# Key pages by byte address, 56 of a tile's 64 page loads on SyncE, and the low parts of weights one slot behind the high parts

## The chip, the cores and the metric

One core of a Trainium2 chip. The time is that of one execution of the program on the chip in device microseconds (us), from the first to the last instruction and the little that lies around them. PE is TensorE, DVE VectorE, ACT ScalarE, POOL GpSimd and SP SyncE. SP computes nothing here: it waits, reads tables and issues DMAs.

## What is computed

Two residual layers, on an input of 64 batches of 32 positions and 512 values, in float32. The first and by far the larger is attention over a paged cache:

```python
q = rope(rmsnorm(x @ Wq.T)); k = rope(rmsnorm(x @ Wk.T)); v = x @ Wv.T       # HQ=32, HK=8 heads, D=128
kc = k_cache[block_table].reshape(B, 512, HK, D)                              # 16 pages of 32 keys per batch
vc = v_cache[block_table].reshape(B, 512, HK, D)
k_all, v_all = concat([kc, k]), concat([vc, v])                               # 544 keys
probs = softmax(where(valid, q . k_all * SCALE, -1e30))
x = x + (probs . v_all) @ Wo.T
```

The second is a small network per session (32 to 64 to 32, with a gelu) on the same array; it makes the tail of the program.

## The kernel before

**Tiles.** The 64 batches are cut into 16 tiles of four batches, so that a tile's rows are 4 x 32 = 128 partitions. The eight key heads are taken two at a time, in four passes over the 16 tiles; there are 64 tile steps, and each consists of eight units u = 0..7, one for a batch and one of the pass's two heads. In a unit PE multiplies queries with 544 keys (`pS`), DVE masks and takes the maximum, ACT takes the exponential, PE transposes it (`pPT`) and multiplies it with the values (`pO`). Beside that the tile projects the next tile's q, k and v (`pF`), in thirds with slots of their own in the eight units (`SLOTS`: "end", "squares", "normalise", "turn"), and the output projection of the tile before.

**Number format.** A float32 product is made from three products of high and low parts: `WH` and `WL` of a weight, `WOH` and `WOL` of an output weight, `KK`'s two halves of a key, `QTH` and `QTL` of a query. ACT makes a high part (`wh`, `woh`), and DVE or POOL subtracts it from the weight to make the low part (`wl`, `wol`). Key pages are split once at the start of their pass and put into the DRAM array `kd`, one page as 128 rows of 512 bytes (64 KB) for the pass's two heads; the pages of the next pass are split in chunks through `KIN` and `KOUT` during this one.

**Order.** It is written out by hand, one program for each engine, with semaphores between them; nothing is scheduled. `pairs()` runs tiles 0 and 1, then a loop over three passes, each with `rest()` (a loop `Fori` of six steps of two tiles, t = 2..13, at L195, then t = 14 and t = 15) and the next pass's tiles 0 and 1; the last pass's `rest()` follows. I call t = 14, 15, 0, 1 a boundary: there the next pass's weights are loaded and split, by twelve units of weights (k = 0..11) and eight output heads (h = 0..7), in the slots of `UNITS_OF` and `HEADS`, one list per unit u. `ON_POOL` and `ON_DVE` say which engine makes a low part. `STAGE`, `KIN`, `QU` are staging places, and SP may load the next unit into one only when the low part of the last one there has been made (`split`, `wo_split`).

**SP's program for a tile** (`tile` in the block of SP): the second to last two groups of the next keys for batch 3 (`keys`, first half, second half, with `TAB` and `XR`, the rotation table and the x of the next tiles, between them), the accumulator out (`acc_out`), `KIN` in even tiles or `kd<-KOUT` in odd ones, then the next tile's keys of batch 0 in two halves, the accumulator in, and batch 2. `keys` waits until the unit that read the old keys of that batch is past (`t_s`) and calls `load_k` (L340, L344): that reads page numbers from the SBUF table `PAGE` into registers, up to 16 in one read, and then issues a DMA for each page, whose address is worked out from the page's number by a register operation. Batch 1 is loaded by ACT (`act`, units 3 to 6, four loads each). So 48 page loads of a tile are SP's and 16 are ACT's. A DMA is issued in the order of its engine's program.

Of the kernel before, what the change touches and what calls it, by code (L numbers as in the profile page):

```python
# [7 lines left out]
F32, F32R = mybir.dt.float32, mybir.dt.float32r  # L8
I32, U32 = mybir.dt.int32, mybir.dt.uint32
ALU = mybir.AluOpType  # L10
# [44 lines left out]

SUB = PSIZE // BLK


def cond_resid_kernel(nc, x, xT, wqkv, wo, norm_w, kT, vc, pages, table, lens, lens_b, sess_c, sess_b, chan, seq,
                      w_sess, b_sess, w2, b2, cst, out):
    ctx = ExitStack()
    with ctx:
# [79 lines left out]
        def bank(name, shape):  # L144
# [14 lines left out]
        tabd = nc.dram_tensor("tabd", (NT, P, 4 * D), F32, kind="Internal").ap()  # L159
        kd = nc.dram_tensor("kd", ((NP * CHUNKS + 2) * CHUNK, P, 4 * S), F32, kind="Internal").ap()  # L160

# [13 lines left out]
            sem("v_" + n) for n in ("kl", "pn", "max", "norm", "otl", "rs", "ss", "var", "qn", "v"))  # L175
        v_qtl, v_xl, v_wl, v_wol, v_op, v_mask, v_idx, v_angle, v_tabs, v_own = (
            sem("v_" + n) for n in ("qtl", "xl", "wl", "wol", "op", "mask", "idx", "angle", "tabs", "own"))
        g_rstd, g_u, g_rope, g_new, g_kl, g_wl, g_wol = (
# [63 lines left out]
        ON_DVE = (0, 2, 4, 6, 8, 9, 11)  # L242
        HEADS = [[0, 1], [2], [3], [4], [5], [6], [7], []]
        STAGED = {0: 4, 1: 4, 2: 5, 3: 5, 4: 6, 5: 6, 9: 7, 10: 7}
# [25 lines left out]
        def landed(e, p, k):  # L270


            if k in STAGED:
                e.wait_ge(d_w[3], ((p - 1) * 7 + (STAGED[k] + 2)) * 16)
            elif k in (6, 7):
                e.wait_ge(d_w[0], (p + 2) * 16)
            else:
                e.wait_ge(d_w[2 if k == 8 else 1], (p + 1) * 16)
# [18 lines left out]
        def wo_split(e, p, hmax, step=None):  # L297


            e.wait_ge(v_wol, p * REP + (hmax // 2 + 1))  # L300
            if hmax:
                if step is not None:
                    e.sem_inc(step, 1)
                e.wait_ge(g_wol, p * REP + (hmax + 1) // 2)

# [60 lines left out]
        def _(sp):  # L366
# [65 lines left out]

            sp.wait_ge(d_page, 16)
            sp.wait_ge(d_kd, AHEAD * 16)
# [30 lines left out]
            def tile(p, T, t, par, ahead, nxt, c):  # L465
# [15 lines left out]
                if known(t) == 1:  # L481
                    wo_split(sp, p, 1, s_step)
                    sp.sem_inc(s_step, 1)
                    load_wo(p, 3)
                if ahead or nxt:
# [7 lines left out]
                if known(t) == 1:  # L493
                    wo_split(sp, p, 2, s_step)
                    sp.sem_inc(s_step, 1)
                    load_wo_kin(p, 5)
                keys(p, T, t, 3, NPP // 2, NPP)
                if known(T) == 1:
# [4 lines left out]
                if c is not None and par == 0:  # L503


                    if known(T) == 0:
                        sp.wait_ge(g_kl, AHEAD)
                    else:
                        sp.wait_ge(v_kl, c - AHEAD)
                        sp.sem_inc(s_step, 1)  # L510
                    if known(t) != 0:
                        wo_split(sp, p, 5, s_step)
                        sp.sem_inc(s_step, 1)
                    sp.dma_start(KIN[:, :], kT[bass.ds(c, 1)].rearrange("a d n -> d (a n)")).then_inc(d_kin[AHEAD - 1], 16)
# [21 lines left out]
                if known(T) != 0:  # L536
                    if known(T) != 1:
# [5 lines left out]
                if ahead == 1 and nxt:  # L543
                    for k in (2, 3):
                        split(sp, p + 1, k)
                        sp.sem_inc(s_step, 1)
                    load_units(sp, p + 1, 4, 2, STAGE[:, :, :], d_w[3])
# [13 lines left out]
                if ahead == 1 and nxt:  # L561

                    sp.wait_ge(g_rope, T * 3 + 6)
                    sp.sem_inc(s_step, 1)
                    load_units(sp, p + 1, 6, 2, AREAS[0], d_w[0])
                    load_units(sp, p + 1, 8, 1, place(8).unsqueeze(1), d_w[2])
# [34 lines left out]
        def _(pool):  # L601
# [89 lines left out]
            def tile(p, T, t, par, ahead, nxt, c):  # L691
                first = known(T) == 0
                for u in range(UN):
# [8 lines left out]
                    if not ahead and not nxt:  # L702
                        if u == 0:

                            pool.wait_ge(f_idx, 1)
                            pool.wait_ge(t_qt, T * 3 + 3)
                        session_weights(range(u, u + 1) if u < 4 else range(2 * u - 4, 2 * u - 2))
                    if ahead or nxt:
# [4 lines left out]
                    if ahead <= 1 and nxt:  # L713
                        for k in UNITS_OF[ahead][u]:
                            if k in ON_POOL:
                                wl(p + 1, k)
                    if known(t) == 1:
                        for h in HEADS[u]:
                            if h % 2:
                                wol(p, h)  # L720

# [10 lines left out]
        def _(act):  # L732
# [99 lines left out]
            def tile(p, T, t, par, ahead, nxt, c):  # L832
                first = known(T) == 0
                for u in range(UN):
# [5 lines left out]
                    if not (first and u < 1):  # L840
                        pt(T, u - 1)
                    if 3 <= u < 7 and (ahead or nxt):
                        if u == 3 and not ahead:

                            act.wait_ge(d_kd, (p * CHUNKS + 2 * CHUNKS) * 16)
                        if u == 3:
# [5 lines left out]
                    if ahead <= 1 and nxt:  # L852
                        for k in UNITS_OF[ahead][u]:
                            wh(p + 1, k)
                    if u == 4 and par == 0 and c is not None:
                        kh(c)
                    if known(t) == 1:
                        if u == 0:

                            act.wait_ge(t_op, T)  # L860
                        for h in HEADS[u]:
                            woh(p, h)
                    if ahead or nxt:
                        for j in thirds("end", u):
                            projected(T + 1, j, 1 - par, p=None if ahead else p + 1)
                        for j in thirds("turn", u):
                            qth(T + 1, j, 1 - par)
# [49 lines left out]
        def _(dve):  # L917
# [125 lines left out]
            rows(0, 0, 0)  # L1043

            xl(0)
            for k in range(4):
# [54 lines left out]
            def tile(p, T, t, par, ahead, nxt, c):  # L1101
                first = known(T) == 0
                for u in range(UN):
# [17 lines left out]
                    if known(t) == 1:  # L1121
                        for h in HEADS[u]:
                            if h % 2 == 0:
                                wol(p, h)
                    if ahead <= 1 and nxt:
                        for k in UNITS_OF[ahead][u]:
                            if k in ON_DVE:
                                wl(p + 1, k)
                    if ahead or nxt:
                        for j in thirds("squares", u):  # L1130
                            squares(T + 1, j)
                        for j in thirds("normalise", u):
# [349 lines left out]
```

## Time and profile before

| | us |
|---|---|
| median of 3 runs (2470.24 to 2471.07) | 2470.31 |
| the profiled execution | 2470.88 |
| its span in the trace | 2468.7 |
| PE busy in it | 2315.7 (94%) |
| DVE / ACT / POOL busy | 1808.3 / 1131.4 / 1108.8 |

The mean granted clock of TensorE is 0.978 of full speed. SP's time doesn't stand in the busy times, since issuing a DMA isn't counted; its queue appears as SPq in the chain, in timelines and in the answers for a line. In the chain "issue" is time in which an engine waited for nothing that the profile shows. A timeline row of an engine's queue gives the first start and the time to the last end of a run of equal instructions.

### The profile page before, as it was taken

Reading aid. Unit: us, or ns where it says so; the run is one execution under the profiler, and the core shown is the slowest. Engines: PE = TensorE matmul, PEld = TensorE weight load, DVE = VectorE, ACT = ScalarE, POOL = GpSimd, SP = SyncE. Lnnn points to the kernel's source line nnn. Section 1 sums busy time; section 2 is a strip of 40 time slices with the busy share of each in tenths; the row PEclk is TensorE's granted clock in tenths of the full one; section 3 lists DMA queues with packets and bytes.
Section 4 is the critical chain, followed back from the end, with each engine's and each line's share of the span. In section 5 each row is a group of like instructions: output and inputs, shape, how many; then the busy total and the mean of one; then the engine's idle time right before and its main releaser. Section 6 shows DMA issues by size and latency. Waiting matters only on the chain.

```text
span 2468.7 us, 64386 instructions
## 1 busy us (share of the span) xinstructions
PE 2315.7 (94%) x15361; PEld 2080.8 (84%) x15361; DVE 1808.3 (73%) x5843; ACT 1131.4 (46%) x2725; POOL 1108.8 (45%) x1341
## 2 busy tenths in 40 slices
PE   2699999999899999999899999999998999999996
PEld 2589999989788999998788999888888999999982
DVE  7667777767776777777676777777777677777766
ACT  3244444444444444444444444444444444444445
POOL 5344454444453454444444445444445344444450
PEclk7799999999999999999999999999999999999999
DMA  8877777778776777777777777777777677777753
GB/s 252 276 222 212 215 230 218 211 210 237 234 235 205 216 222 220 214 215 229 239 221 224 208 217 232 218 208 218 230 238 238 189 215 211 212 207 212 217 169 126
DMA packets 723517, 538.24 MB, mean 218 GB/s; under 512 B 78704, under 2 KB 638080, under 8 KB 723200
## 3 DMA queue, kind: packets, MB, share of 16 engines
q1 hardware_dynamic: 538176, 330.11, 45.0%
q0 software_dynamic: 37408, 134.78, 18.0%
q10 hardware_dynamic: 147680, 70.84, 10.2%
q14 instruction: 200, 1.64, 0.2%
q8 instruction: 53, 0.87, 0.1%
HBM read 492.43 MB, written 47.19 MB: 219 GB/s over the span
## 4 chain that ended last, share of the span: by engine, by line
PE 43%; SPq 30%; issue 14%; DVE 6%; ACTq 2%; DMA 2%; ACT 2%; POOL 1%; DVEq 0%; POOLq 0%
SPq L344 23%; PE pF L1224 17%; PE pO L1316 9%; PE pS L1224 8%; PE pPT L1297 4%; SPq L340 4%; PE pO L1317 2%; ACTq L344 2%; PE pQ L1269 1%; DVE PB L945 1%; PE pPN L1298 1%; DVE QU L979 1%; SPq L396 1%; SPq L391 0%; DMA STAGE<-in_wqkv 0%
## 5 line engine op out<-in xcount | busy, mean ns | idle before, releaser
L750 ACT ACTIVATE PB<-PB,BIAS 128x544 f32<-128x544 f32 x512 | 384.3, 751 | 698.4 <-DVE BIAS L945 697.6
L945 DVE CUSTOM_DVE_ANT_0 PB<-pS,MASK 128x544 f32<-128x544 f32 x512 | 369.8, 722 | 354.3 <-PE pS L1224 350.0
L1316 PEld LDWEIGHTS pO<-PTS,VV 128*128 128x128 f32 x4096 | 532.0, 194 | 83.4 <-DVE OTL L928 48.7
L1316 PE MATMUL pO<-PTS,VV 128*128 128x128 f32 x4096 | 551.9, 278 | 36.9 <-DVE OTL L928 35.9
L612 POOL DMA_INDIRECT VV<-in_vc,IDXC x256 | 275.1, 1074 | 586.7 <-PE pO L1317 430.9
L1224 PE MATMUL pS<-KK,QTH 128*128 128x288 f32 (+1 forms) x2048 | 459.6, 314 | 2.1 <-DVE QTL L928 0.9
L633 POOL TENSOR_TENSOR RSTD<-RV,EXPO 128x4 f32<-128x4 f32 (+1 forms) x192 | 184.3, 960 | 561.8 <-DVE RV L983 561.8
L1224 PE MATMUL pF<-WH,XH 128*128 128x512 f32 x768 | 316.9, 413 | 58.3 <-DVE XL L928 18.3
L1297 PE MATMUL pPT<-IDENT,PB 128*128 128x128 f32 x2048 | 334.7, 286 | 0.0
L1224 PEld LDWEIGHTS pS<-KK,QTH 128*128 128x128 f32 x2048 | 324.4, 192 | 3.3 <-issue 3.0
L1224 PE MATMUL pF<-WH,XL 128*128 128x512 f32 x768 | 315.1, 410 | 0.0
L1224 PE MATMUL pF<-WL,XH 128*128 128x512 f32 x768 | 309.5, 403 | 0.0
L1224 PE MATMUL pS<-KK,QTL 128*128 128x288 f32 (+1 forms) x1024 | 299.3, 292 | 0.0
L734 ACT ACTIVATE PTS<-pPT 128x512 f32<-128x512 f32 x512 | 296.5, 579 | 0.3 <-PE pPN L1298 0.3
L1297 PEld LDWEIGHTS pPT<-IDENT,PB 128*128 128x128 f32 x2048 | 288.8, 209 | 0.2
L645 POOL TENSOR_TENSOR QU<-QU,TAB 128x512 f32<-128x512 f32 (+1 forms) x192 | 252.0, 1313 | 69.8 <-DVE QU L989 61.6
L960 DVE TENSOR_SCALAR PB<-PB,RS 128x544 f32<-128x544 f32 x512 | 262.6, 513 | 18.0
L734 ACT ACTIVATE OTH<-pO 128x128 fp32r<-128x128 f32 x512 | 140.2, 274 | 215.9 <-PE pO L1317 210.3
L1224 PE MATMUL pF<-WOH,OTH 128*128 128x512 f32 x512 | 215.6, 421 | 16.4 <-POOL WOL L655 15.7
L1224 PEld LDWEIGHTS pF<-WH,XH 128*128 128x128 f32 x768 | 146.4, 191 | 85.5 <-issue 19.9
L1224 PE MATMUL pF<-WOL,OTH 128*128 128x512 f32 x512 | 209.6, 409 | 0.0
L1224 PE MATMUL pF<-WOH,OTL 128*128 128x512 f32 x512 | 204.6, 400 | 0.0
(110 smaller groups left out, 3871.0 us busy)
## 6 DMA issues: line engine op xcount, KB each, us to landing
KK<-kd SPq DMA_DIRECT2D x3088, 64.0 KB
KK<-kd ACTq DMA_DIRECT2D x1008, 64.0 KB
ACC<-accd SPq DMA_DIRECT2D x64, 256.0 KB
accd<-ACC SPq DMA_DIRECT2D x64, 256.0 KB, 2.7
XR<-in_xT SPq DMA_DIRECT2D x63, 256.0 KB, 3.1
TAB<-tabd SPq DMA_DIRECT2D x63, 256.0 KB, 3.0
kd<-KOUT SPq DMA_DIRECT2D x26, 512.0 KB, 4.1
STAGE<-in_wqkv SPq DMA_DIRECT2D x13, 512.0 KB, 4.3
```

Source lines behind the costliest of these rows:

```text
L340: _, ids = nc.values_load_multi_w_load_instructions(row, engines=(e.engine,), min_val=0, max_val=PAGES - 1, skip_runtime_bounds_check_beca ...
L344: e.dma_start(KK[:, b, lo + i, :, :, :].rearrange("p h l k -> p (h l k)").bitcast(F32), kd[bass.ds(p * PAGES + page, 1)].rearrange("a d n ...
L612: nc.gpsimd.indirect_dma_start(out=VV[:, b, :, :].rearrange("p k c -> p (k c)"), out_offset=None, in_=vc, in_offset=bass.IndirectOffsetOnA ...
L633: nc.gpsimd.tensor_tensor(RSTD[:, h0:h0 + n], RV[:, h0:h0 + n], EXPO[:, 0:n], ALU.pow).then_inc(g_rstd, 1)
L645: nc.gpsimd.tensor_tensor(u, by_head(QN[:, cols], n), c, ALU.mult).then_inc(g_u, 1)
L734: return nc.scalar.activation(dst, src, ACT.Copy, **kw)
L750: nc.scalar.activation(PB[:, u % 2, :], PB[:, u % 2, :], ACT.Exp, bias=BIAS[:, u:u + 1], scale=-1.0, accum_out=RSUM[:, u:u + 1]).then_inc( ...
L945: nc.vector.tensor_tensor_reduce(out=PB[:, u % 2, :], in0=pSC, in1=MASK[:, u // 2 % 2, :], scale=-SCALE, scalar=3e38, op0=ALU.add, op1=ALU ...
L960: nc.vector.tensor_scalar(PB[:, u % 2, :], PB[:, u % 2, :], RS[:, u:u + 1], None, ALU.mult).then_inc(v_norm, 1)
L1224: last = mm(dst, a, b, start=(i == 0), stop=(i == total - 1))
L1297: turn(pPT[:, k * P:(k + 1) * P], PB4[:, u % 2, k, :], IDENT[:, :])
L1316: mm(pO[:, 0:P], VV[:, b, k, hk * D:(hk + 1) * D], PTS[:, u % 2, k, :], start=(k == 0), stop=False)
```

## The change

Four things, with no change of what is computed.

- The page table is turned into `PLACE`, a table of byte offsets for every pass, by four DVE operations at the start. `load_k` reads offsets from it, and addresses `kd` as an array of bytes, so that a load's address is a register as it was read.
- SP loads the first half of batch 1 as well (its `keys` call for that, with a wait and a table read), 56 loads in all; ACT loads two in each of units 4 to 7.
- `TAB` and `XR` follow both halves of batch 3's keys, and `KIN` no longer waits for output weights.
- `HIGH` and `LOW`, `HEADS_HIGH` and `HEADS_LOW` replace `UNITS_OF` and `HEADS`: a high part is made up to a slot ahead of its low part, and some change between POOL and DVE. POOL makes low parts ahead of its part in rmsnorm and rope, ACT makes the high parts of weights behind `projected`. Unit 6 is loaded by itself, ahead of units 4 and 5.

```diff
+PAGE_BYTES = P * 4 * S * 4
+        PLACE = sb("PLACE", [B, NP * NPP], I32)
-        UNITS_OF = {1: [[], [], [0, 1], [], [], [2, 3], [], [4, 5]], 0: [[], [6, 7, 8], [9, 10, 11], [], [], [], [], []]}
-        ON_POOL = (1, 3, 5, 7, 10)
-        HEADS = [[0, 1], [2], [3], [4], [5], [6], [7], []]
+        HIGH = {1: [[], [0, 1], [], [], [2, 3], [], [4, 5], [6]], 0: [[7, 8], [9, 10], [11], [], [], [], [], []]}
+        LOW = {1: [[], [], [0, 1], [], [], [2, 3], [], [4, 5]], 0: [[6], [7, 8], [9, 10], [11], [], [], [], []]}
+        ON_POOL = (1, 2, 3, 5, 7, 9)
...
+        HEADS_LOW = [[0, 1], [2], [3, 4], [], [5], [], [6, 7], []]
+        HEADS_POOL, HEADS_DVE = (1, 3, 4, 7), (0, 2, 5, 6)
...
         def load_k(e, p, t, b, lo, hi):
-            row = bass.at_runtime_partition(PAGE[0:1, lo:hi], t * BT + b)
-            _, ids = nc.values_load_multi_w_load_instructions(
-                row, engines=(e.engine,), min_val=0, max_val=PAGES - 1,
+            row = bass.at_runtime_partition(PLACE[0:1, bass.ds(p * NPP + lo, hi - lo)], t * BT + b)
+            _, places = nc.values_load_multi_w_load_instructions(
+                row, engines=(e.engine,), min_val=0, max_val=(NP * PAGES - 1) * PAGE_BYTES,
                 skip_runtime_bounds_check_because="the DMA itself checks its address against kd")
-            for i, page in enumerate(ids):
-                e.dma_start(KK[:, b, lo + i, :, :, :].rearrange("p h l k -> p (h l k)").bitcast(F32),
-                            kd[bass.ds(p * PAGES + page, 1)].rearrange("a d n -> d (a n)")).then_inc(d_k[b], 16)
+            for i, at in enumerate(places):
+                e.dma_start(KK[:, b, lo + i, :, :, :].rearrange("p h l k -> p (h l k)").bitcast(U8),
+                            kd_bytes[bass.ds(at, PAGE_BYTES)].rearrange("(d n) -> d n", d=P)).then_inc(d_k[b], 16)
...
-                if ahead or nxt:
-
-                    sp.wait_ge(g_rope, T * 3 + 3)
-                    load_tab(t + 1 if ahead else 0)
...
+                keys(p, T, t, 3, NPP // 2, NPP)
                 if known(t) == 1:
                     wo_split(sp, p, 2, s_step)
                     sp.sem_inc(s_step, 1)
                     load_wo_kin(p, 5)
-                keys(p, T, t, 3, NPP // 2, NPP)
+                if ahead or nxt:
+
+                    sp.wait_ge(g_rope, T * 3 + 3)
+                    load_tab(t + 1 if ahead else 0)
...
-                    if known(t) != 0:
-                        wo_split(sp, p, 5, s_step)
-                        sp.sem_inc(s_step, 1)
                     sp.dma_start(KIN[:, :], kT[bass.ds(c, 1)].rearrange("a d n -> d (a n)")).then_inc(d_kin[AHEAD - 1], 16)
...
                     keys(p1, T + 1, t1, 0, NPP // 2, NPP)
+                    keys(p1, T + 1, t1, 1, 0, NPP // 2)
...
                 if ahead == 1 and nxt:
-                    for k in (2, 3):
-                        split(sp, p + 1, k)
-                        sp.sem_inc(s_step, 1)
+                    sp.wait_ge(g_rope, T * 3 + 5)
+                    sp.sem_inc(s_step, 1)
+                    load_units(sp, p + 1, 6, 1, place(6).unsqueeze(1), d_w[0])
+                    split(sp, p + 1, 3)
+                    sp.sem_inc(s_step, 1)
                     load_units(sp, p + 1, 4, 2, STAGE[:, :, :], d_w[3])
...
-                    if 3 <= u < 7 and (ahead or nxt):
+                    if u >= 4 and (ahead or nxt):
...
-                        load_k(act, p1, t1, 1, (u - 3) * 4, (u - 2) * 4)
+                        load_k(act, p1, t1, 1, u * 2, u * 2 + 2)
...
+            for p in range(NP):
+                nc.vector.tensor_scalar(PLACE[:, p * NPP:(p + 1) * NPP], PAGE[:, :], float(PAGE_BYTES),
+                                        float(p * PAGES * PAGE_BYTES), ALU.mult, ALU.add).then_inc(v_place, 1)
```

What stands in the rows of SP at the head of the loop of two tiles, before; an "ISA" on L344 is the address operation of one load:

```order
L340 ISA [waits t_s]
L340 TENSOR_LOAD PAGE
L344 ISA
L344 DMA KK<-kd 128x128
L344 ISA
L344 DMA KK<-kd 128x128
...
L381 ISA [waits g_rope]
L381 DMA TAB<-tabd 128x512
```

And in the changed program at the same place:

```order
L351 TENSOR_LOAD PLACE
L355 DMA KK<-kd 128x512 x8
L351 ISA [waits t_s]
L351 TENSOR_LOAD PLACE
L355 DMA KK<-kd 128x512 x8
L503 ISA
L392 ISA [waits g_rope]
L392 DMA TAB<-tabd 128x512
```

The address operations between the loads are gone, a load's row counts bytes, and `TAB` stands behind sixteen loads in place of eight.

The second place is POOL in tile 1, where output heads' low parts (`WOL`) are made, before:

```order
L612 DMA VV<-in_vc,IDXC 128x1024 [waits d_tabs7,v_idx,t_pv]
L633 TENSOR_TENSOR RSTD<-RV,EXPO 128x2 [waits v_var]
L655 TENSOR_TENSOR WOL<-STAGE,WOH 128x512 [waits a_woh]
L626 COPY KK<-KN 128x128 [waits t_s]
L633 TENSOR_TENSOR RSTD<-RV,EXPO 128x4 [waits v_var]
```

And in the changed program:

```order
L625 DMA VV<-in_vc,IDXC 128x1024 [waits d_tabs7,v_idx,t_pv]
L668 TENSOR_TENSOR WOL<-STAGE,WOH 128x512 [waits a_woh] x2
L646 TENSOR_TENSOR RSTD<-RV,EXPO 128x2 [waits v_var]
L639 COPY KK<-KN 128x128 [waits t_s]
L646 TENSOR_TENSOR RSTD<-RV,EXPO 128x4 [waits v_var]
```

Two low parts now stand ahead of the reciprocal root, where one stood behind it.

## Rows read from the trace of the kernel before

**Rows 1.** The page's chain that ended last, by engine and by line.

```profile
PE 43%; SPq 30%; issue 14%; DVE 6%; ACTq 2%; DMA 2%; ACT 2%; POOL 1%; DVEq 0%; POOLq 0%
SPq L344 23%; PE pF L1224 17%; PE pO L1316 9%; PE pS L1224 8%; PE pPT L1297 4%; SPq L340 4%; PE pO L1317 2%; ACTq L344 2%; PE pQ L1269 1%; DVE PB L945 1%; PE pPN L1298 1%; DVE QU L979 1%; SPq L396 1%; SPq L391 0%; DMA STAGE<-in_wqkv 0%
```

**Rows 2.** Windows: length, busy us of PE PEld DVE ACT POOL, clock, DMA share, GB/s.

```profile
160.80:587.60 426.80, 421.30 (x2858) 385.93 (x2857) 316.11 (x1050) 197.14 (x486) 192.98 (x240) 0.99 0.74 217
748.70:1169.00 420.30, 419.24 (x2859) 384.08 (x2857) 317.03 (x1050) 197.31 (x486) 192.92 (x240) 1.00 0.75 219
1169.00:1331.50 162.50, 147.83 (x954) 132.51 (x953) 115.83 (x362) 75.67 (x182) 77.01 (x89) 0.96 0.77 229
1331.50:1757.50 426.00, 421.98 (x2859) 385.62 (x2857) 315.13 (x1050) 196.97 (x486) 192.90 (x240) 1.00 0.73 217
1918.10:2371.80 453.70, 453.44 (x3097) 416.09 (x3096) 339.51 (x1131) 210.52 (x519) 207.90 (x260) 1.00 0.72 210
```

**Rows 3.** Line L195, pass 1, SP and PE: duration min/median/max, first and last start.

```profile
L195 SPq FUSED_REGOPS  x5: 174/174/174, 818.8 to 1105.3; - x5
...
L195 PEldq FUSED_REGOPS  x5: 145/145/145, 816.6 to 1096.4; - x5
```

**Rows 4.** Waits of the whole run: us in total, times, longest us.

```profile
ACT KOUT L734 <- DMA KIN<-in_kT: 39.3, 13, 7.8
```

**Rows 5.** Line L195 in pass 3, SP and PE.

```profile
L195 SPq FUSED_REGOPS  x5: 73/73/78, 1990.6 to 2268.1; - x5
...
L195 PEldq FUSED_REGOPS  x4: 59/59/59, 2056.3 to 2265.5; - x4
```

**Rows 6.** SP's timeline in pass 1: start us, us, instruction and count.

```profile
820.00 4.09 SPq L344 DMA_DIRECT2D KK<-kd  x8
824.40 0.33 SPq L381 DMA_DIRECT2D TAB<-tabd  x1
...
831.98 0.34 SPq L514 DMA_DIRECT2D KIN<-in_kT  x1
833.32 8.90 SPq L344 DMA_DIRECT2D KK<-kd  x16
...
904.27 4.01 SPq L344 DMA_DIRECT2D KK<-kd  x8
```

**Rows 7.** Pieces of the chain in tile 0: start us, us, what.

```profile
85.37 0.04 SPq L344
...
85.44 0.03 SPq L344
...
85.50 0.35 SPq L344
```

**Rows 8.** Line L344 on SP in pass 1, its DMA instruction alone.

```profile
L344 SPq DMA_DIRECT2D KK<-kd x473: 327/333/824, 820.0 to 1169.6; - x158
```

**Rows 9.** SP's timeline where DMAs follow one another at once.

```profile
1222.50 0.33 SPq L335 DMA_DIRECT2D QU<-in_wqkv  x1
1222.89 0.42 SPq L381 DMA_DIRECT2D TAB<-tabd  x1
...
2394.12 1.79 SPq L417 DMA_DIRECT2D VV<-accd  x4
```

**Rows 10.** SP's waits from tile 2 to the start of pass 3.

```profile
SPq L546 <- POOL WL L655: 10.0, 3, 3.3
SPq L546 <- DVE WL L928: 4.4, 3, 2.2
...
SPq L557 <- DVE KOUT L928: 3.7, 2, 2.1
```

**Rows 11.** PE's waits from tile 2 to the tail.

```profile
PE pF L1224 <- POOL WOL L655: 11.8, 3, 3.9
PE pF L1224 <- POOL WL L655: 8.2, 3, 2.8
```

**Rows 12.** Line L936 on DVE, a small operation on a table of indices.

```profile
L936 DVE TENSOR_SCALAR IDXC<-IDX,PAIR x64: 217/223/230, 14.5 to 2354.9; 128x4 uint32 x48, 128x4 uint32<-128x4 int32 x16
```

More of the change, by code:

```diff
@@ L8 @@
 F32, F32R = mybir.dt.float32, mybir.dt.float32r
-I32, U32 = mybir.dt.int32, mybir.dt.uint32
+I32, U32, U8 = mybir.dt.int32, mybir.dt.uint32, mybir.dt.uint8
 ALU = mybir.AluOpType
@@ L159, in cond_resid_kernel @@
         tabd = nc.dram_tensor("tabd", (NT, P, 4 * D), F32, kind="Internal").ap()
-        kd = nc.dram_tensor("kd", ((NP * CHUNKS + 2) * CHUNK, P, 4 * S), F32, kind="Internal").ap()
+        kd_tensor = nc.dram_tensor("kd", ((NP * CHUNKS + 2) * CHUNK, P, 4 * S), F32, kind="Internal")
+        kd = kd_tensor.ap()
+        kd_bytes = kd_tensor.reshape([(NP * CHUNKS + 2) * CHUNK * PAGE_BYTES // 4]).bitcast(U8).ap()
         d_idx, d_cst, d_small, d_x0, d_tab, d_xr, d_acc, d_out, d_wk = (
@@ L175, in cond_resid_kernel @@
             sem("v_" + n) for n in ("kl", "pn", "max", "norm", "otl", "rs", "ss", "var", "qn", "v"))
-        v_qtl, v_xl, v_wl, v_wol, v_op, v_mask, v_idx, v_angle, v_tabs, v_own = (
-            sem("v_" + n) for n in ("qtl", "xl", "wl", "wol", "op", "mask", "idx", "angle", "tabs", "own"))
+        v_qtl, v_xl, v_wl, v_wol, v_op, v_mask, v_idx, v_angle, v_tabs, v_own, v_place = (
+            sem("v_" + n) for n in ("qtl", "xl", "wl", "wol", "op", "mask", "idx", "angle", "tabs", "own", "place"))
         g_rstd, g_u, g_rope, g_new, g_kl, g_wl, g_wol = (
@@ L275, in landed @@
             elif k in (6, 7):
-                e.wait_ge(d_w[0], (p + 2) * 16)
+                e.wait_ge(d_w[0], (p * 2 + (k - 5)) * 16)
             else:
@@ L297, in wo_split @@
         def wo_split(e, p, hmax, step=None):
-            e.wait_ge(v_wol, p * REP + (hmax // 2 + 1))
+            e.wait_ge(v_wol, p * REP + sum(h <= hmax for h in HEADS_DVE))
             if hmax:
@@ L303, in wo_split @@
                     e.sem_inc(step, 1)
-                e.wait_ge(g_wol, p * REP + (hmax + 1) // 2)
+                e.wait_ge(g_wol, p * REP + sum(h <= hmax for h in HEADS_POOL))
         def by_head(ap, n):
@@ L431, in _ @@
             load_wo(0, 0)
-            sp.wait_ge(d_page, 16)
+            sp.wait_ge(v_place, NP)
             sp.wait_ge(d_kd, AHEAD * 16)
@@ L484, in tile @@
                     load_wo(p, 3)
+                keys(p, T, t, 3, NPP // 2, NPP)
+                if known(t) == 1:
+                    wo_split(sp, p, 2, s_step)
+                    sp.sem_inc(s_step, 1)
+                    load_wo_kin(p, 5)
                 if ahead or nxt:
@@ L492, in tile @@
                         load_x(sp, t + 2 if ahead >= 2 else 1 - ahead)
-                if known(t) == 1:
-                    wo_split(sp, p, 2, s_step)
-                    sp.sem_inc(s_step, 1)
-                    load_wo_kin(p, 5)
-                keys(p, T, t, 3, NPP // 2, NPP)
                 if known(T) == 1:
@@ L564, in tile @@
                     sp.sem_inc(s_step, 1)
-                    load_units(sp, p + 1, 6, 2, AREAS[0], d_w[0])
+                    load_units(sp, p + 1, 7, 1, place(7).unsqueeze(1), d_w[0])
                     load_units(sp, p + 1, 8, 1, place(8).unsqueeze(1), d_w[2])
@@ L707, in tile @@
                         session_weights(range(u, u + 1) if u < 4 else range(2 * u - 4, 2 * u - 2))
+                    if ahead <= 1 and nxt:
+                        for k in LOW[ahead][u]:
+                            if k in ON_POOL:
+                                wl(p + 1, k)
+                    if known(t) == 1:
+                        for h in HEADS_LOW[u]:
+                            if h in HEADS_POOL:
+                                wol(p, h)
                     if ahead or nxt:
@@ L712, in tile @@
                             rope(T + 1, j)
[L713 to L720, printed above, removed]
             def after(T):
@@ L841, in tile @@
                         pt(T, u - 1)
-                    if 3 <= u < 7 and (ahead or nxt):
-                        if u == 3 and not ahead:
+                    if u >= 4 and (ahead or nxt):
+                        if u == 4 and not ahead:
                             act.wait_ge(d_kd, (p * CHUNKS + 2 * CHUNKS) * 16)
-                        if u == 3:
+                        if u == 4:
                             act.wait_ge(t_s, done(T, 3))
@@ L850, in tile @@
                         p1, t1 = (p, t + 1) if ahead else (p + 1, 0)
-                        load_k(act, p1, t1, 1, (u - 3) * 4, (u - 2) * 4)
-                    if ahead <= 1 and nxt:
-                        for k in UNITS_OF[ahead][u]:
-                            wh(p + 1, k)
+                        load_k(act, p1, t1, 1, u * 2, u * 2 + 2)
                     if u == 4 and par == 0 and c is not None:
@@ L860, in tile @@
                             act.wait_ge(t_op, T)
-                        for h in HEADS[u]:
+                        for h in HEADS_HIGH[u]:
                             woh(p, h)
@@ L865, in tile @@
                             projected(T + 1, j, 1 - par, p=None if ahead else p + 1)
+                    if ahead <= 1 and nxt:
+                        for k in HIGH[ahead][u]:
+                            wh(p + 1, k)
+                    if ahead or nxt:
                         for j in thirds("turn", u):
@@ L1043, in _ @@
             rows(0, 0, 0)
+            dve.wait_ge(d_page, 16)
+            for p in range(NP):
+                nc.vector.tensor_scalar(PLACE[:, p * NPP:(p + 1) * NPP], PAGE[:, :], float(PAGE_BYTES),
+                                        float(p * PAGES * PAGE_BYTES), ALU.mult, ALU.add).then_inc(v_place, 1)
             xl(0)
@@ L1121, in tile @@
                     if known(t) == 1:
-                        for h in HEADS[u]:
-                            if h % 2 == 0:
+                        for h in HEADS_LOW[u]:
+                            if h in HEADS_DVE:
                                 wol(p, h)
                     if ahead <= 1 and nxt:
-                        for k in UNITS_OF[ahead][u]:
+                        for k in LOW[ahead][u]:
                             if k in ON_DVE:
@@ L1130, in tile @@
                         for j in thirds("squares", u):
+                            if ahead == 0 and j == 1:
+                                split(dve, p + 1, 11)
                             squares(T + 1, j)
```

6 lines of the change are left out of this document (3 added, 3 removed).

## The prediction

> **What bounds the kernel now.** I read four views in this order. First the chain of waits [rows 1]: beside PE's matmuls 30% of the span runs over SP, 23% on one line, L344, the page loads. So SP's queue is a path of its own, though SP computes nothing. Then the windows by stage [rows 2]: the twelve tiles t=2..13 take 426.8, 420.3 and 426.0 us in passes 0, 1 and 2, while in pass 3 thirteen tiles take 453.7 us with PE busy for 453.4, so 34.9 us a tile, or 69.7 per loop step of two tiles, is what PE needs when nobody holds it up (six steps: 418.4). The four tiles around a change of pass take 162.5 us where four such tiles would take 139.6.
>
> Third, the loop's own control line L195 on both engines [rows 3]. SP comes by at 818.8 and four steps later at 1105.3: 71.6 us a step. PE comes by at 816.6 and 1096.4: 70.0. SP is therefore 2.2 us behind at the start of this pass and 8.9 at its end, and PE does not suffer yet; in passes 0 and 2 the same drift costs PE 8 us each. The view of SP's waits has no line at all for this pass, so these 71.6 us are pure issuing: **SP's issue time is the pace in passes 0 to 2**. Where it bites is ACT, which waits for the keys' KIN load in 13 places, 39.3 us in all [rows 4]. In pass 3, without key splitting, SP's step takes 69.4 (1990.6 to 2268.1, four steps) against PE's 69.7 (three steps, 2056.3 to 2265.5) [rows 5]: level.
>
> Fourth, what a load costs [rows 6]: eight loads go from first start to last end in 4.01 us, the last takes 0.33, so one comes every (4.01 - 0.33)/7 = 0.526 us. Sixteen with a read of the page table between the halves take 8.90: 14 normal steps are 7.36, the ends 0.33, and the one with the read 1.21, so an added read costs 0.69.
>
> **The change part by part.** *Byte addresses.* Per load SP now runs an address operation, a move and the DMA; the pieces start at 85.37, 85.44 and 85.50 [rows 7]. The changed program has no address operation per load, only the move and the DMA. Taking out 0.07 to 0.08 gives 0.526 - 0.08 = 0.446 us. But the DMA instruction is not of fixed length: its median is 0.333 [rows 8], and where one follows another at once it takes 0.42 (1222.50 ends at 1222.83, the next starts at 1222.89 and ends at 1223.31), so ends lie 0.48 apart; four DMAs of another kind in a row take 1.79 from first start to last end; less the first's own length, 0.33 to 0.42, that is 0.46 to 0.487 for each of the other three [rows 9]. It looks as if a DMA cannot be finished sooner than some 0.475 after the one before. The Trainium skill (Perfetto Trace Analysis, DMA Instruction — HWDGE) says that the reported span of such an instruction begins when its semaphores are met and includes a wait for the descriptor generator to be free; the rows agree, as 0.42 against 0.33 shows.
>
> No row has a DMA, a move and a DMA, so the price is bounded: 0.38 if the move goes too (0.526 - 0.14), 0.446 if there is no floor, 0.526 if nothing is saved. I take **0.475**, since the back-to-back rows are the nearest thing to what the new program issues, and they come from the same queue.
>
> *56 and 8 loads.* SP issues 112 loads per step where it issued 96: 112 x 0.475 - 96 x 0.526 = 53.2 - 50.5 = +2.7 us. The eight further loads of a tile come with one more wait and table read, two per step: 2 x 0.69 = +1.4. Two loads each of ACT's four groups go; ACT has room, and it was not the pace, so nothing is gained there.
>
> *High and low parts, wo_split.* In the loop the wait on the output weights ahead of KIN goes: -0.2 at most. It never waited there in this pass, so only its issue is saved. **Step: 71.6 + 2.7 + 1.4 - 0.2 = 75.5 us**, against PE's 69.7.
>
> *TAB and XR behind both halves.* TAB is issued 4.4 us after the step's first load and KIN 12.0 after it [rows 6]. With eight loads and a read ahead of it TAB comes some 4 us later, KIN about 1 sooner. SP issues the same, so the step keeps its length; what shifts is how far SP may lag before PE feels it, by a few us once. I count nothing. TAB's later landing is covered by the units 0 to 2 that PE works on before POOL's rotation of unit 3 reads it; if that cover is gone, the rotation starts up to 4 us late, and behind it on POOL the gathers of the values wait, but it is SP's lag that ends last.
>
> *Boundary (t=14, 15, 0, 1).* SP issues 224 loads for 192: 224 x 0.475 - 192 x 0.526 = +5.4; four reads, +2.8; one more DMA (unit 6 goes alone) and its register work, +1.5: +9.7. Against that stand SP's waits for POOL's and DVE's low parts and for KOUT, (10.0 + 4.4 + 3.7)/3 = 6.0 per boundary [rows 10], all of which the new order makes earlier or passes later. I count them gone. Net +3.7. PE's own waits there for low parts, (11.8 + 8.2)/3 = 6.7 [rows 11], go as well, but are not a gain while SP is behind.
>
> *Start.* Four small table operations on DVE at 0.22 each [rows 12], nearly 1 us, and a later TAB in tile 0, 0 to 4: +2.
>
> *Sum.* Each of passes 0 to 2: six steps x 3.9 = +23.4, as the old step already sat at the limit of SP's lag or ended there, so the slack is the same. Three passes +70, three boundaries +11. Pass 3: SP's step goes from 69.4 to 73.3, six steps 439.8 against 418.4, 21 us more, less what lag is left free, 8.9 - 4.0 = 5 at most (SP enters at 1990.6, PE's step began 69.7 before 2056.3, so 4.0 behind [rows 5]): +18. Start +2. In all **+101**, rounded down to +99 for the 1 or 2 us of lag that KIN's earlier issue gives once. The profiled execution took 2470.88 (span 2468.7), 0.6 above the median of the runs, 2470.31; so 2470.9 + 99 = **2570 us**.
>
> **What the range must hold.** The whole sum hangs on one number: SP issues 112 x 24 steps + 224 x 3 = 3360 loads there, so 0.010 us on a load is 34 us. For 0.46 to 0.487, the bounds that [rows 9] set, the time is 2520 to 2611.
>
> **Rivals.** *Faster: the load is 0.42 or less.* Then the step is 71.6 - 50.5 + 112 x 0.42 + 1.2 = 69.3, and PE is the pace again. The point of decision is 0.424. For: the address operation is gone, and if the move, too, can run under the DMA ahead of it, 0.38 is reached. Against: no two DMAs on SP end closer than 0.47 in these rows. Price: the loops fall to PE's pace, 426.8 + 420.3 + 426.0 - 3 x 418.4 = -18; the boundaries lose at least PE's waits for low parts, 6.7, and at most the 23 above 139.6, say 9 each, -27; start +2. That is 2428, at best 2390. I give it 0.14.
>
> *No change: the load is about 0.44.* SP's step is then 71.6 - 50.5 + 49.3 + 1.2 = 71.6, as before; boundaries 224 x 0.44 - 101.0 + 2.8 + 1.5 - 6.0 = -4 each, start +2: 2460 to 2470. This is the case without a floor. For: nothing says that a move between two DMAs doesn't count into the 0.475. Chance 0.13.
>
> *No change, since issue time is not the pace.* The Trainium skill (DMA: Bandwidth & Descriptors, Issuing engines are not separate DMA queues) says that the engine which starts a DMA only decides whose sequencer time it takes, which is usually small beside the transfer. By that, moving 8 loads from ACT to SP would leave 2471. Worked out from rows: the loads would have to be late for their bytes and not their issue, but then SP would drift without pure issuing, and [rows 3] with no wait line speak against it. Chance 0.04.
>
> *Much slower: the load stays at 0.526* (the move then takes the time that the address operation took). The step is +8.4 + 1.2 = +9.6, 18 steps +173, boundaries (16.8 + 2.8 + 1.5 - 6.0) x 3 = +45, pass 3 about +52: 2740. Against: fewer instructions between the DMAs. Chance 0.06.
>
> **How the numbers follow.** The forecast (SP at 0.46 to 0.487 a load) has 0.63, the rivals 0.14, 0.13, 0.04 and 0.06. The predicted time is the forecast's, 2570. The range takes the forecast, both cases of no change and the upper part of the faster one: 2440 to 2615; outside stay 0.11 below and 0.06 above. About 0.2% is what a measurement of this kernel can tell from no change. Faster: 0.14 and 0.04 of the no-change cases, 0.18. Within: 0.11. Slower: 0.63, 0.06 and 0.02, so 0.71.
>
> **What would show it.** Right: the changed kernel's load comes every 0.47 to 0.48 us in groups of eight, with the DMA itself at 0.35 to 0.37; SP's L201 line comes every 75 us in all four passes; PE's windows of t=2..13 are near 450 us; SP has no waits in the loop, and PE has gaps that ACT and POOL hand on from late keys, KIN and TAB. Wrong: PE's step at 69.7 with SP waiting for t_s (a cheap load), PE's new waits in units with the low parts (then the slots decide, not SP), or boundaries that take the most of the change.

## The result, and the profile after

| | us |
|---|---|
| before, median of 4 runs (2470.24 to 2472.55) | 2470.69 |
| changed, median of 4 runs (2571.96 to 2579.74) | 2574.57 |
| ratio, with its 95% interval | 1.0422 (1.0403 to 1.0440) |
| profiled execution of the changed kernel, its span | 2576.03, 2573.9 |

The change costs 4.2%, 104 us for 99 forecast. The spans differ by 105.2 us, and the windows with the same events as borders say where they lie.

The windows of the changed kernel, in the columns of [rows 2] (length, busy us of PE, PEld, DVE, ACT and POOL, clock, DMA share, GB/s), tiles 0 and 1 first, then loops and boundaries in turn, and pass 3:

```profile
60.40:157.00 96.60, 67.54 (x425) 59.28 (x424) 63.87 (x210) 35.15 (x85) 38.57 (x44) 0.85 0.84 260
157.00:611.30 454.30, 429.86 (x2859) 392.84 (x2858) 319.35 (x1051) 201.07 (x488) 198.91 (x240) 0.97 0.70 204
611.30:779.10 167.80, 149.16 (x955) 133.43 (x954) 115.71 (x361) 75.93 (x182) 81.00 (x92) 0.95 0.76 224
779.10:1232.70 453.60, 431.02 (x2857) 392.97 (x2857) 319.57 (x1050) 200.47 (x486) 196.65 (x238) 0.97 0.69 203
1232.70:1400.60 167.90, 149.01 (x955) 134.82 (x953) 116.34 (x361) 76.56 (x182) 80.96 (x92) 0.94 0.75 224
1400.60:1856.70 456.10, 430.87 (x2858) 393.25 (x2858) 319.75 (x1050) 200.78 (x486) 197.72 (x238) 0.97 0.69 202
...
2020.00:2476.90 456.90, 454.91 (x3097) 415.81 (x3095) 344.16 (x1132) 214.30 (x521) 215.71 (x260) 1.00 0.71 209
```

Against [rows 2] the twelve tiles of t = 2..13 take 454.3, 453.6 and 456.1 us instead of 426.8, 420.3 and 426.0: +91 us together. The boundary of 162.5 us is one of 167.9 now; the three together are 15 us longer. Pass 3's thirteen tiles grew by 3.2 only (456.9 for 453.7), and tiles 0 and 1 became 3.8 us shorter (96.6 for 100.4). The tail kept its 97. Together that is the whole difference of 105.

PE's busy time in a loop rose by 9 to 12 us, as its mean granted clock fell from 0.99 to 1.00 of full speed to 0.97. But PE stands still for 23 to 25 us of each of these loops, so it isn't its clock that sets their length.

The page's chain that ended last, of the changed kernel, by engine and by line:

```profile
SPq 73%; issue 16%; PE 6%; DVE 3%; DMA 1%; ACT 1%; DVEq 0%; ACTq 0%
SPq L355 56%; SPq L351 10%; PE pF L1247 2%; PE pO L1339 1%; SPq L402 1%; SPq L407 1%; PE pS L1247 1%; SPq L336 1%; SPq L392 1%; PE pPT L1320 0%; DMA TAB<-tabd 0%; SPq L372 0%; SPq L345 0%; DVE PB L1068 0%; SPq L522 0%
```

SP's share went from 30% [rows 1] to 73%, and of PE's 43% it is 6% that is left: the chain that ended last now runs over SP's loads (L355) and its table reads (L351).

The loop's control line on SP and on PE in pass 1, and the loads and table reads on SP in that pass:

```profile
L201 SPq FUSED_REGOPS  x5: 168/168/169, 864.0 to 1166.9; - x5
...
L201 SPq COMPARE_BRANCH  x4: 45/48/50, 937.3 to 1164.5; - x4
...
L201 PEldq FUSED_REGOPS  x5: 145/145/145, 850.8 to 1155.4; - x5
...
L355 SPq DMA_DIRECT2D KK<-kd x658: 332/381/1453, 779.0 to 1230.0; - x165
L355 SPq MOVE KK<-kd x657: 29/29/38, 779.5 to 1230.0; - x165
...
L351 SPq TENSOR_LOAD <-PLACE x72: 522/543/1626, 784.3 to 1231.5; - x72
```

SP's step is (1166.9 - 864.0)/4 = 75.7 us, PE's (1155.4 - 850.8)/4 = 76.2: PE goes at SP's pace, and SP waits for nobody: the view of its waits has no line from tile 2 to the start of pass 3. The load's DMA instruction has grown from 0.333 [rows 8] to 0.381, though the data and the queue are the same. Between consecutive loads of a group on SP the trace shows, in the median, before: a gap of 0.191 and a DMA of 0.333, 0.524 from end to end; changed: a gap of 0.093 and a DMA of 0.381, 0.474. So the gap shrank by 0.098 and the DMA took back 0.048 of it. The first load of a group, which follows a table read, takes 0.333 in both kernels: the load isn't longer because it is addressed in bytes, but because it follows the last one sooner.

SP's timeline in the changed kernel, a step in pass 0 (as [rows 6]):

```profile
300.32 3.66 SPq L355 DMA_DIRECT2D KK<-kd  x8
304.36 0.33 SPq L402 DMA_DIRECT2D ACC<-accd  x1
306.15 20.33 SPq L355 DMA_DIRECT2D KK<-kd  x32
326.77 0.33 SPq L392 DMA_DIRECT2D TAB<-tabd  x1
...
328.69 0.34 SPq L522 DMA_DIRECT2D KIN<-in_kT  x1
```

Eight loads in 3.66 where [rows 6] had 4.01. TAB stands behind 32 loads in a row (batch 2 of the tile before, then both halves of batch 3), and it is TAB for which the others now wait:

```profile
DVE QU L1013 <- DMA TAB<-tabd: 117.8, 46, 8.1
...
POOL QU L658 <- DMA TAB<-tabd: 86.2, 30, 7.1
```

That is from the waits of the whole run; the load of keys into KIN, for which ACT waited 39.3 us before [rows 4], has no line there any more.

### The profile page after: what moved, and what is told of

Its sections match the earlier page's. It is cut to its first block, busy times and chain, and to the rows that moved or that the text cites. A ratio compares the mean times of both kernels' runs of the same rounds, so it can differ in the third digit from the quotient of the medians.

```text
span 2573.9 us, 60606 instructions
## 1 busy us (share of the span) xinstructions
PE 2347.4 (91%) x15361; PEld 2105.7 (82%) x15361; DVE 1825.5 (71%) x5844; ACT 1147.1 (45%) x2725; POOL 1147.0 (45%) x1344
## 3 DMA queue, kind: packets, MB, share of 16 engines
q1 hardware_dynamic: 610800, 363.17, 47.9%
## 4 chain that ended last, share of the span: by engine, by line
SPq 73%; issue 16%; PE 6%; DVE 3%; DMA 1%; ACT 1%; DVEq 0%; ACTq 0%
SPq L355 56%; SPq L351 10%; PE pF L1247 2%; PE pO L1339 1%; SPq L402 1%; SPq L407 1%; PE pS L1247 1%; SPq L336 1%; SPq L392 1%; PE pPT L1320 0%; DMA TAB<-tabd 0%; SPq L372 0%; SPq L345 0%; DVE PB L1068 0%; SPq L522 0%
## 5 line engine op out<-in xcount | busy, mean ns | idle before, releaser
L1339 PE MATMUL pO<-PTS,VV 128*128 128x128 f32 x4096 | 561.5, 281 | 133.6 <-DVE OTL L942 132.7
L1247 PE MATMUL pS<-KK,QTH 128*128 128x288 f32 (+1 forms) x2048 | 469.2, 319 | 8.2 <-POOL KK L639 7.3
L658 POOL TENSOR_TENSOR QU<-QU,TAB 128x512 f32<-128x512 f32 (+1 forms) x192 | 269.8, 1405 | 195.0 <-DVE QU L1003 108.2
L1320 PE MATMUL pPT<-IDENT,PB 128*128 128x128 f32 x2048 | 341.1, 290 | 2.9 <-DVE PB L974 2.9
L1247 PEld LDWEIGHTS pS<-KK,QTH 128*128 128x128 f32 x2048 | 332.5, 197 | 9.5 <-POOL KK L639 7.1
L974 DVE TENSOR_SCALAR PB<-PB,RS 128x544 f32<-128x544 f32 x512 | 291.2, 569 | 18.0
L1013 DVE TENSOR_TENSOR QU<-QU,TAB 128x512 f32<-128x512 f32 (+1 forms) x192 | 116.9, 609 | 124.4 <-DMA TAB<-tabd 117.8
```

What stands on the lines that cost most here:

```text
L658: nc.gpsimd.tensor_tensor(u, by_head(QN[:, cols], n), c, ALU.mult).then_inc(g_u, 1)
L974: nc.vector.tensor_scalar(PB[:, u % 2, :], PB[:, u % 2, :], RS[:, u:u + 1], None, ALU.mult).then_inc(v_norm, 1)
L1247: last = mm(dst, a, b, start=(i == 0), stop=(i == total - 1))
L1320: turn(pPT[:, k * P:(k + 1) * P], PB4[:, u % 2, k, :], IDENT[:, :])
L1339: mm(pO[:, 0:P], VV[:, b, k, hk * D:(hk + 1) * D], PTS[:, u % 2, k, :], start=(k == 0), stop=False)
```

## The experiments

Theory A is the prediction's: SP's issue time is the pace, and a load is as long as the queue takes to finish one DMA behind another. Its rivals: B, TAB's late place is what costs; C, a load addressed in bytes is slower in itself; D, a load costs the sum of its instructions and has no floor.

**TAB and XR back between the halves.**

```diff
+                if ahead or nxt:
+                    sp.wait_ge(g_rope, T * 3 + 3)
+                    load_tab(t + 1 if ahead else 0)
...
                 keys(p, T, t, 3, NPP // 2, NPP)
```

> The changed kernel with one part undone: TAB and XR are issued between the two halves of batch 3's keys again; 56 loads stay on SP and 8 on ACT. Theory A (SP's issue time is the pace): SP issues the same instructions, so its step of two tiles stays at 76 us and the time within 10 us of the changed kernel's 2574.6; only what PE waits for changes, from TAB to KIN. Theory B (TAB behind sixteen loads is late, and that is what costs): PE's waits on the rotation go and the time falls by 50 us or more, to 2470 to 2525.

Measured: 2581.8 us, ratio to before 1.0432 (1.0414 to 1.0449). The waits of the whole run:

```profile
ACT KOUT L747 <- DMA KIN<-in_kT: 93.7, 18, 7.1
...
DVE QU L1013 <- DMA TAB<-tabd: 35.4, 22, 5.1
...
POOL QU L658 <- DMA TAB<-tabd: 19.5, 13, 4.2
```

TAB's waits fall from 117.8 and 86.2 to 35.4 and 19.5 us, KIN's come from nothing to 93.7, and the time is no shorter. B falls: which transfer ends last was an effect of SP's lag, and its place in the program only chose the name of the wait.

**48 and 16 loads.**

```diff
-                    keys(p1, T + 1, t1, 1, 0, NPP // 2)
...
-                        load_k(act, p1, t1, 1, u * 2, u * 2 + 2)
+                        load_k(act, p1, t1, 1, (u - 4) * 4, (u - 3) * 4)
```

> The changed kernel with 48 loads on SP and 16 on ACT (four in each of units 4 to 7), all else as changed, TAB late too. Theory A: SP's step falls by 16 x 0.474 + 2 x 0.69 = 9.0 us from 76.0 to 67.0, to 64.8 if the 2.4 us pause at the head of SP's loop goes with the shorter body; both are under PE's 69.7, so t=2..13 takes 418 to 421 us in every pass, the boundaries 150 to 160, and the whole 2415 to 2445. Theory B (TAB's place): above 2500. Theory C (a load addressed in bytes is slow in itself, 0.38 us instead of 0.33): the loads stay at 0.474, which is still less than 0.526.

Measured: 2456.3, ratio 0.9932 (0.9915 to 0.9948). Eight loads a tile from SP to ACT, with two reads a step and a pause at the head of SP's loop that goes with them (below, at 54 and 10 loads), are worth 118 us, but the time is above the expected 2415 to 2445: the loops are at 427 to 430, where 418 to 421 was expected. SP's own part came out as A has it, since SP now waits for PE, 39.3 us in six steps of 71, so that its own step is about 64.5 (64.8 expected). Pass 1, and SP's waits in it:

```profile
735.10:1164.80 429.70, 424.33 (x2857) 386.47 (x2857) 318.86 (x1049) 197.97 (x485) 194.42 (x238) 1.00 0.74 216
```

```profile
SPq L473 <- PE pS L1246: 39.3, 12, 4.2
```

Waits of the other engines in that window:

```profile
ACT XH L746 <- issue: 15.4, 12, 1.7
DVE XL L941 <- ACT XH L746: 14.3, 11, 1.6
PEld pF L1246 <- DVE XL L941: 7.6, 11, 1.1
PE pF L1246 <- DVE XL L941: 4.9, 10, 0.8
```

Once per tile PE waits for the low part of x (XL), which waits for ACT's high part (XH), which stands in unit 7 behind ACT's last four loads. That is a new wait, and it fits ACT's loads having moved from units 3 to 6 to units 4 to 7. To tell it from TAB's place:

**The same with TAB between the halves.**

> The changed kernel with 48 and 16 loads (ACT four in each of units 4 to 7) and TAB between the halves again; against e2_share48 only TAB's place differs. If TAB's place costs the 0.7 us that a tile is above 34.86 in e2_share48: loops at 419, time 2425 to 2435. If ACT's loads in unit 7 cost it, by holding back the high part of x for the next tile but one: as e2_share48, 428 to 430 per loop and 2450 to 2460.

Measured: 2457.8, ratio 0.9920 (0.9894 to 0.9946), loops 428 to 430. So it isn't TAB. That it is the place of ACT's loads shows in the last kernel of this section, which differs from this one only in having them in units 3 to 6: 2416.8, loops 418 to 421, and no wait for XL in pass 1.

**Byte addresses alone**, put into the kernel before (PLACE, its four DVE operations, and the new load_k; nothing else of the change).

> The kernel before with one part of the change alone: the table of byte offsets and loads addressed by it; 48 and 16 loads, slots and order as before. Theory A: a load costs 0.474 on SP instead of 0.526, the step falls by 96 x 0.052 = 5 us to 66.6 (64.2 without the pause at the loop's head), PE is the pace in the loops, t=2..13 at 418 to 421 in all passes, boundaries a few us shorter, 2430 to 2450. Theory C (byte addressing makes the DMA itself slower and gains nothing): 2465 to 2475 or more.

Measured: 2439.6, ratio 0.9866 (0.9850 to 0.9883). Pass 1 and the boundary behind it:

```profile
734.30:1152.90 418.60, 418.60 (x2858) 384.32 (x2858) 317.28 (x1050) 198.25 (x486) 194.37 (x240) 1.00 0.76 223
1152.90:1308.90 156.00, 144.73 (x954) 128.67 (x953) 116.22 (x362) 75.43 (x182) 77.15 (x89) 0.99 0.77 233
```

PE is busy for the whole of the loop. C falls: byte addresses alone are a gain of 1.3%.

**56 and 8 loads alone**, with page numbers and an address operation.

```diff
                     keys(p1, T + 1, t1, 0, NPP // 2, NPP)
+                    keys(p1, T + 1, t1, 1, 0, NPP // 2)
...
-                        load_k(act, p1, t1, 1, (u - 3) * 4, (u - 2) * 4)
+                        load_k(act, p1, t1, 1, u * 2 + 2, u * 2 + 4)
```

> The kernel before with one part of the change alone: 56 loads on SP and 8 on ACT, with page numbers and an address operation per load as before. Theory A: SP's step is 71.6 + 16 x 0.526 + 2 x 0.69 = 81.4 us, six of them 488 per pass for the 424 of before, boundaries some 18 longer, pass 3 at 79 a step: 2740 to 2780. A theory by which issue time is hidden: 2470 to 2500.

Measured: 2794.3 (one run), 320 us over the kernel before (2474.1 beside it) and 14 over the top of the expected 2740 to 2780: SP's step is 83.4 us by its branches in pass 1, where 81.4 was expected. A load at the old price, which was the prediction's slowest rival with 2740, is worse still as a kernel; the changed kernel, with the same split, byte addresses and the new slots, is 220 us faster than this.

**Constant addresses**, which take the move away. This kernel leaves out the page lookup: slot i of a batch always reads page i.

```diff
-                            kd_bytes[bass.ds(at, PAGE_BYTES)].rearrange("(d n) -> d n", d=P)).then_inc(d_k[b], 16)
+                            kd_bytes[(lo + i) * PAGE_BYTES:(lo + i + 1) * PAGE_BYTES].rearrange("(d n) -> d n", d=P)).then_inc(d_k[b], 16)
```

> The changed kernel, 56 loads on SP and 8 on ACT, but each load's address is a constant of the program (slot i of a batch always reads page i), so that no move stands between two DMAs; the table is still read. It leaves out the page lookup. Theory A with a floor (a DMA on a queue ends no sooner than 0.474 us after the one before it): loads still come every 0.474 us, the DMA instruction itself growing from 0.38 to 0.42; the loop's body is shorter by 112 instructions, so the 2.4 us at its head go, step 73.6 instead of 76.0, time 2525 to 2545. Theory D (a load costs the sum of its instructions, 0.474 - 0.06 = 0.41): step 67, PE the pace again, time below 2460.

Measured: 2403.9 (one run), under the 2460 that D gives. But this doesn't decide for D: with the addresses unused, the table reads were gone from SP's loop too. The next kernel keeps every read, as each group's first load takes its address from the table; the other loads leave out the page lookup:

> As e6_fixed, whose loop had lost its table reads with the moves, but the first load of each group takes its address from the table, so that every read stays; the other loads are constant and leave out the page lookup. Theory A with a floor: 112 loads at 0.474 as in the changed kernel, all twelve reads, no pause of 2.4 us at the loop's head since the body is shorter by 98: a step of 73.6 us, or 72 to 73.6 if a read that fills one register is a little cheaper; 2490 to 2545. Theory D (a load costs the sum of its instructions, 0.41 without its move): 98 x 0.41 + 14 x 0.474 for 53.1 is 6.3 less, step 67, PE the pace, below 2450.

Measured: 2529.4 (one run), within A's 2490 to 2545 and far above D's 2450; SP's step is 72.5 to 73.8 in passes 0 to 2. The loads on SP, first with the constant address everywhere, then with all but one of a group:

```profile
L355 SPq DMA_DIRECT2D KK<-kd x3592: 322/432/7203, 42.6 to 2308.3; - x200
```

```profile
L355 SPq DMA_DIRECT2D KK<-kd x3592: 331/432/5321, 43.2 to 2445.8; - x200
```

The move is gone and the DMA instruction has become 0.432; the gap between two is 0.042, and the ends are 0.474 apart, as with the move. So gap + DMA is 0.191 + 0.333 in the kernel before, above the floor, and 0.093 + 0.381 and 0.042 + 0.432 at it. A constant address doesn't make the DMA long in itself: a group's first load, which follows no other closely, takes 0.339 in the median with constant addresses. D falls: what the sequencer saves below 0.474, the DMA takes back. The first of these two kernels shows in passing that the twelve reads of a step are worth 3 us or more: without them SP's step was at PE's 69.7, and SP waited for PE again.

**54 and 10 loads:** SP loads six of batch 1's pages, ACT the other ten in units 4 to 7.

> The changed kernel with 54 loads on SP and 10 on ACT. The body of SP's loop has 302 recorded instructions instead of 310 (301 had a pause of 0.25 us at its head in pass 3, 310 one of 2.4). If the pause hangs on the body's length: step 76.0 - 4 x 0.474 - 2.2 = 71.9 us, time 2485 to 2505. If it hangs on something else in passes 0 to 2 (the key split, the number of queues): step 74.1, time 2525 to 2545.

Measured: 2494.3 (one run). The loop's control line on SP, in pass 1:

```profile
L201 SPq COMPARE_BRANCH  x4: 45/45/45, 906.0 to 1120.1; - x4
L201 SPq FUSED_REGOPS  x4: 158/158/158, 906.3 to 1120.3; - x4
```

From the branch to the first instruction of the next step it is 0.2 us here; in the changed kernel it is 1164.5 to 1166.9, 2.4 us. SP's step is (1120.3 - 906.3)/3 = 71.3. So two loads fewer a tile took 4.4 us from the step, and less than half of that is the loads. Recorded instructions of SP in one step, with the pause at the loop's head: 369 before (2.4 to 3.9 us) and 310 changed (2.4 to 2.7), 357 in pass 3 before (2.5 to 3.2), against 302 here and 301 in pass 3 of the changed kernel (0.2 to 0.3), and 270 with 48 loads (0.2). The Trainium skill (Runtime: NRT & Kernel Launch, Instruction fetch mechanics) says that the instruction memory of most engines holds two blocks of 256 instructions, is refilled ahead in order, and that a taken branch to a place outside these two stalls until it is fetched. The runs agree as far as they go: a jump back over 302 recorded instructions costs 0.2 us and one over 310 costs 2.4. Length and the place of the loop within a block changed together in these kernels, so which of the two sets the border is open.

**The slots alone**, in the kernel before (HIGH and LOW, HEADS_HIGH and HEADS_LOW, unit 6 by itself, KIN without its wait).

> The kernel before with the slots of high and low parts, the separate unit 6 and KIN without its wait on output weights, as in the change; loads by page number, 48 and 16, TAB between the halves. e9_best and e3_bytes differ by these slots and lie 23 us apart, where PE is the pace. If SP hides their gain in the kernel before: loops 424 to 427 as before, boundaries not under 158, 2462 to 2470. If SP's waits of 6 us per boundary were on the path: boundaries 153 to 157, start 6 us shorter, 2440 to 2456.

Measured: 2456.9, ratio 0.9924 (0.9905 to 0.9943), between the two ranges, 0.9 above the second: loops 423 to 426 as in the kernel before, boundaries 161, 160 and 154, tiles 0 and 1 shorter by 3.6. So neither case holds as it was put: SP hides all or most of the gain at two boundaries, and not at the third and at the start.

**The parts that gain, together:** byte addresses and slots as in the change; 48 and 16 loads, ACT's in units 3 to 6, and TAB between the halves as before.

> The changed kernel's byte addresses and slots with 48 and 16 loads, ACT's in units 3 to 6 and TAB between the halves, as before the change. Against e3_bytes only the slots of the high and low parts differ. If the slots are worth what e2_share48's boundaries show (152 instead of 156 us each, and 7 us at the start): loops 418.6, boundaries 151, pass 3 at 453, time 2415 to 2432. If they are worth nothing: 2440, as e3_bytes.

Measured: 2416.8, ratio 0.9752 (0.9726 to 0.9777): faster than both kernels, by 2.5% and by 6%. Pass 1 and the boundary behind it:

```profile
723.50:1144.20 420.70, 420.70 (x2859) 385.90 (x2858) 317.88 (x1050) 198.33 (x486) 192.79 (x238) 0.99 0.76 221
1144.20:1295.70 151.50, 142.89 (x953) 128.45 (x953) 117.20 (x360) 75.63 (x182) 79.61 (x92) 0.98 0.81 241
```

The slots are worth 23 us where SP is not the pace (2439.6 to 2416.8), and SP waits for PE again, in the waits of SP from tile 2 to pass 3:

```profile
SPq L473 <- PE pS L1246: 64.6, 22, 3.7
```

## Why the prediction held, and where its terms were off

*SP's issue time is the pace.* Shown: SP has no wait between tile 2 and pass 3, its share of the chain is 73%, and 16 loads a step more or less move the time by 118 us (byte addresses) and 320 (page numbers). But the old step's 71.6 us were not "pure issuing": 2.4 to 3.9 of them were a pause at the head of SP's loop. In passes 0 to 2 this did no harm to the sum, as the changed step has a pause of 2.4 to 2.7.

*A load costs 0.475.* Shown, 0.474 in the median, and for the reason given: it is a floor between the ends of these DMAs on SP's queue, as the kernels with constant addresses show. The DMA itself is 0.381, a little above the 0.35 to 0.37 given as a sign. The value was a choice from [rows 9]; the forecast hung on it.

*An added read costs 0.69, the step is 75.5.* Measured 75.7 in pass 1, and 76.3 and 76.2 by the branches of passes 0 and 2. Some loads take longer than the floor, so that the 112 take 55 us of a step and not 53.2; an added read, with its wait, is nearer 0.9 (11.6 us for twelve, 9.8 for ten before); other instructions of SP and its pause give 1 us back.

*Each pass of loops +23.4, "the slack is the same".* **This term was too small: +30.3 on average.** By the branches of SP's loops, its six steps in pass 1 or 2, with the way in from the boundary, took 433 us before and 460 after, +27, as the first step, 75 to 76 before, is 79 to 80 now, which the other steps' price did not show. And SP fell behind PE by 6 to 13 us in such a pass before (433 less PE's 426.8, 420.3 and 426.0), a lag that PE did not feel, but by 4 to 6 after (460 less 453.6 and 456.1): the boundary, where it used to catch up, is at SP's pace too, so it enters the loop with less of a lead.

*Boundaries +3.7 each.* +4.9 each, as SP's 257 issues there are the pace; SP's waits of [rows 10] are gone as forecast, and so is PE's gain from the new slots, until SP is relieved.

*Pass 3 +18.* **This was wrong in its mechanism, not only in its size: it is +3.2.** I took the old step of 69.4 and added 3.9 to it. But 2.5 to 3.2 of the 69.4 were the pause at the head of SP's loop: the branch back stood at 2265.4, and the instruction that [rows 5] shows last at 2268.1. I had read the one and not the other. The changed body is shorter there (301 for 357) and the pause went:

```profile
L201 SPq COMPARE_BRANCH  x5: 45/45/53, 2096.8 to 2377.0; - x5
...
L201 SPq FUSED_REGOPS  x6: 68/68/80, 2024.6 to 2377.3; - x6
```

SP's step is (2377.0 - 2096.8)/4 = 70.1, level with PE.

*Start +2.* -3.8: the slots shortened the first two tiles, as the kernel with the slots alone shows (-3.6). The table's four operations do not show: with byte addresses alone tile 2 starts as early as in the kernel before, within 0.1 us.

So the 101 of the sum came out as 105, because +21 in the loops, +4 at the boundaries, -15 in pass 3 and -6 at the start nearly cancel. That the total is so near is in part luck; the pace, the load's price and the step are not.

*Which transfer is late.* The prediction expected gaps from keys, KIN and TAB. Of keys, KIN's keys and TAB it is TAB alone; with TAB moved back it is mostly KIN, and the time is no shorter.

*Rivals.* "0.42 or less" and "about 0.44" fall with the floor, and "stays at 0.526" with the measured 0.474. (The range was said to hold the upper part of the first of these, but its lower end, 2440, lies above 2428, the longest time given for that case.) "Issue time is not the pace" falls with SP's chain and the kernels with other shares: 0.474 us, 112 times, are 53 of a step of 76. The Trainium skill (DMA: Bandwidth & Descriptors, Issuing engines are not separate DMA queues) calls the sequencer's time usually small beside the DMA itself. Here it isn't small: by the profile's page of the changed kernel SP's queue moved 363 MB in 47.9% of the 16 engines' span of 2573.9 us, from which I estimate 0.22 us of the engines' time for 64 KB, against 0.474 of SP's.

## What to carry to other kernels

Where a queue issues without a wait for a whole stage, its sum of issues is that stage's time: count them, price one by the distance between two ends and not by the instruction's own length, and look at the head of its loop for a pause that goes or comes with the body's length. A saving per issue and a shift of more issues to the same engine are two changes; here the first gained 1.3% and the second lost more than that, and only kernels with one of them each could tell. Slack that a stage used may have been won in the stage before, so price a chain of stages by the pace of the one engine through all of them.

## What the runs showed of the hardware that I had not expected

The same DMA instruction takes 0.333, 0.381 or 0.432 us, depending on how soon it follows another; between two page loads the ends are 0.474 us apart in the median on SP, 0.470 at the least, and 0.48 on ACT, in every kernel here that addresses pages by the byte or by a constant. A loop of SP pauses for 2.4 us or more at its head with 310 recorded instructions in a step and for 0.2 with 302.
